# Gate spreads in a mixture-of-experts stage: products over 128 rows of weights instead of 32, the added rows zero

### What does this kernel compute?

```python
def _swiglu(x, wg, wd, wu):
    return jax.nn.silu(x @ wg.T) * (x @ wu.T) @ wd.T
...
router_logits = x @ gate_w.T
_, sel = lax.top_k(router_logits + expert_bias, TOP_K)
raw = jnp.take_along_axis(router_logits, sel, axis=-1)
rw = jax.nn.softmax(raw.astype(jnp.float32), axis=-1).astype(x.dtype)
g = jnp.zeros((T, E), x.dtype).at[jnp.arange(T)[:, None], sel].add(rw)
routed = jnp.zeros_like(x)
for e in range(E):
    routed = routed + g[:, e:e + 1] * _swiglu(x, w1[e], w2[e], w3[e])
shared = _swiglu(x, sw1, sw2, sw3)
out = (shared + routed).reshape(B, S, Hd)
```

### What does the change do?

The 16 spreads read 128 rows of `SEL` and `GT` instead of 32. Rows 32 to 127 of `GT` are set to zero by two new GpSimd memsets, 32 and 64 rows, behind the making of the half-precision identity; TensorE waits for both ahead of the first spread. With `SPREAD_ROWS = 2 * E` that branch of the program was not built before.

```diff
-            SPREAD_ROWS = 2 * E
+            SPREAD_ROWS = P
...
                                 if SPREAD_ROWS > 2 * E:
-                                    pe.wait_ge(padded_gates, 1)
+                                    pe.wait_ge(padded_gates, 2)
...
                         if SPREAD_ROWS > 2 * E:
                             pool.wait_ge(ident_made, 1)
-                            nc.gpsimd.memset(GT[2 * E:, :], 0.0).then_inc(padded_gates, 1)
+                            nc.gpsimd.memset(GT[2 * E:4 * E, :], 0.0).then_inc(padded_gates, 1)
+                            nc.gpsimd.memset(GT[4 * E:, :], 0.0).then_inc(padded_gates, 1)
```

### What did one profiled run look like?

One profiled execution on the slowest core, in us unless ns is written; L12 is line 12 of the kernel. 1 busy time (PEld: TensorE's weight loads), 2 busy tenths in 40 slices (PEclk: granted clock), 3 DMA queues, 4 the chain that ended last, 5 costly groups with the idle time before them and its releaser, 6 DMA issues. The chain is left out here.

```text
span 315.8 us, 6721 instructions; the slowest of 8 cores (308.8 to 315.8 us)
## 1 busy us (share of the span) xinstructions
PE 270.7 (86%) x2308; PEld 152.8 (48%) x2308; DVE 240.4 (76%) x571; ACT 190.1 (60%) x397; POOL 145.2 (46%) x195
## 2 busy tenths in 40 slices
PE   5588899999988999999988937867489898999996
PEld 5455355656545556465544525322374356643332
DVE  0788788989989799898897982799757724777663
ACT  1172577786775777777766725999102573546543
POOL 8346764990879808946050511455331001007661
PEclk9699699999999899999999995799789999999999
DMA  6865616437285062652400100000001100000000
GB/s 146 229 183 141 179 53 220 128 89 204 86 247 133 6 182 70 227 136 65 137 4 6 50 0 0 0 0 2 2 1 50 51 3 2 2 0 0 0 4 33
DMA packets 24420, 24.26 MB, mean 77 GB/s; under 512 B 3665, under 2 KB 22418, under 8 KB 24002
## 3 DMA queue, kind: packets, MB, share of 16 engines
q1 hardware_dynamic: 23280, 19.62, 22.3%
q0 software_dynamic: 528, 3.34, 3.1%
q10 hardware_dynamic: 578, 0.86, 1.0%
HBM read 16.33 MB, written 7.34 MB: 75 GB/s over the span
## 5 line engine op out<-in xcount | busy, mean ns | idle before, releaser
L822 DVE TENSOR_REDUCE M<-PS 128x8 f32<-128x1024 f32 x72 | 87.4, 1219 | 7.9 <-PE PS L532 6.1
L711 ACT ACTIVATE PT<-PS 128x512 f32<-128x512 f32 x144 | 82.5, 602 | 13.1 <-PE PS L551 12.4
L551 PE MATMUL PS<-QDW,KPB 97*128 97x512 f16 x144 | 55.4, 394 | 2.7 <-DMA QDW<-MT 2.0
L575 PE MATMUL PS<-PT,VR 128*25 128x128 f32 x1152 | 39.8, 280 | 0.0
L575 PEld LDWEIGHTS PS<-PT,VR 128*25 128x25 f32 x1152 | 29.4, 105 | 7.5 <-issue 4.0
L532 PE MATMUL PS<-KD,HL 32*128 32x512 f16 x144 | 28.9, 393 | 2.8 <-DVE KD L801 1.0
L982 PE MATMUL PS<-onesf 128*128 128x128 f32 x164 | 28.5, 324 | 2.0 <-DVE onesf L970 1.1
L722 ACT COPY OT<-PS 128x256 f32<-128x256 f32 x36 | 13.4, 372 | 24.4 <-PE PS L575 24.4
L1443 POOL TENSOR_TENSOR HLE<-HE,HH 128x512 f16<-128x512 f32 x15 | 17.3, 1156 | 23.1 <-ACT HH L1559 23.0
L409 POOL TENSOR_TENSOR NWT<-MV,CONST 128x4 f32<-128x4 f32 x14 | 2.9, 206 | 52.6 <-DVE MV L784 26.3
L982 PEld LDWEIGHTS PS<-onesf 128*128 128x128 f32 x164 | 24.8, 230 | 4.5 <-issue 3.3
(11 more groups left out here) (222 smaller groups left out, 597.0 us busy)
## 6 DMA issues: line engine op xcount, KB each, us to landing
k_scratch<-HL SPq DMA_DIRECT2D x27, 128.0 KB, 2.6
KPB<-k_scratch SPq DMA_DIRECT2D x9, 384.0 KB
q_scratch<-HL SPq DMA_DIRECT2D x27, 128.0 KB, 2.9
QDW<-q_scratch SPq DMA_DIRECT2D x36, 96.0 KB
w_raw<-in_w POOLq DMA_DIRECT2D x3, 1024.0 KB, 6.4
CX<-in_ctxT SPq DMA_DIRECT2D x9, 256.0 KB, 3.4
X<-in_x SPq DMA_DIRECT2D x8, 256.0 KB, 7.1
packed<-in_packed ACTq DMA_DIRECT2D x1, 581.0 KB
```

The costliest lines, as they stand in the source:

```text
L551: nc.tensor.matmul(bank[2 + g % 2], KP[u][0:MROW + 1, g, tok], QD[u][0:MROW + 1, g, :, tok], start=first, stop=True).then_inc(st_mm, 1)
L575: ins = nc.tensor.matmul(bank[4][32 * c:32 * c + VS, half * S:(half + 1) * S], values[:, start:start + VS], PT[:, b % 2, n // HG, n % HG * ...
L711: nc.scalar.activation(PT[:, b % 2, g, :], bank[2 + g % 2], ACT.Exp, scale=SCALE).then_inc(exped, 1)
L822: nc.vector.tensor_reduce(M[:, b % 2, 2 * HG * half:2 * HG * (half + 1)], PS[:, at:at + 1024].rearrange("p (h t) -> p h t", t=S), AX.X, AL ...
```

### How long did it take before?

| | |
|---|---|
| time, median of 3 runs | 317.1 us (316.67 to 317.11) |
| time of the profiled execution | 317.61 us |
| its span (slowest core, core 7) | 315.8 us |
| spans of the 8 cores | 308.8 to 315.8 us |
| TensorE busy (matmul) | 270.7 us, 86% |
| VectorE, ScalarE, GpSimd busy | 240.4, 190.1, 145.2 us |
| stage from 283.4 to 308.0 us: granted TensorE clock | 1.00 |
| in it, TensorE, VectorE, ScalarE, GpSimd busy | 24.60, 16.16, 12.87, 16.18 of 24.60 us |

### What was expected?

The prediction took TensorE to bound the experts' stage. Saving 3.1 us over 15 spread places, with memsets at about zero, gave 317.1 - 3.1 = 314.0 us, between 313.2 and 315.3; faster 0.94, same 0.04, slower 0.02.

### Did it help?

New time over old: 0.9915, so faster.

| | before | after |
|---|---|---|
| time, median of 6 runs each | 316.88 us (316.06 to 317.32) | 314.82 us (313.17 to 316.37) |
| time of the profiled execution | 317.61 us | 314.71 us |
| its span (slowest core) | 315.8 us (core 7) | 312.9 us (core 4) |
| experts' stage, start of the first product of L1509 to start of the last copy (L1582), on that core | 44.29 us | 41.26 us |

The ratio after to before is 0.9915, with a 95% interval of 0.9887 to 0.9942: faster by 0.6 to 1.1%, or 1.8 to 3.6 us. The ratios leave out executions that the chip ran in a slower state, as it did one of the six after (316.37 us) and the profiled one of the 64-row experiment. The experts' stage ran at a granted clock of 1.00 on the slowest core of every profile shown here and lasts the same on the 8 cores to 0.03 us, so its lengths can be compared.

A forecast was written before the change was run, and what follows sets the result against it.

The forecast's parts named there:

- What bounds the stage: Experts' stage: TensorE is the bound, its chain almost wholly matmuls from 268 us, no other engine until the last copy.
- Where the gaps come from: At 15 spread places: changing between 32-row and full-height tiles; both distances fall from 0.32 to 0.21 us, saving 3.1 us.
- The rival that nothing is saved: At the spreads: gap due to their wait or bank; memsets delay VectorE's router chain, giving 317.4 us; held unlikely.
- The case between, some 315 us: Experts' stage: GpSimd's low parts, about 1.17 us each, come late and keep part of the gain; held unlikely.
- The price of the memsets: Two memsets on idle GpSimd: about zero on the path, perhaps 0.1 us if they slow VectorE in the router.
- The sum: Whole kernel: 317.1 us less 3.1 us for the spreads' 15 places gives 314.0 us.

### Why was the prediction right?

**The main cause.** The kernel got faster because TensorE no longer changes the height of its weight tile 30 times in the experts' stage (from the first product of L1509 to the start of the last copy, 44.29 us before and 41.27 us after). A 32-row spread among 128-row products stood 0.32 us from each neighbour, a 128-row spread stands 0.21 to 0.22 us from them. There are 15 places with spreads (the first two stand together), and from the first spread to the end of the chain 29.27 us became 26.15 us: 3.12 us, or 0.21 us for each place.

What costs is the change and not the small product: with the 32-row spreads issued two by two, the same products took 1.16 us less.

**What bounds the stage: right.** The prediction took TensorE for the bound up to the last copy. After the change the chain of waits is still TensorE's alone, and the last 21 products still run without a break (4.65 us before, 4.55 us after; the first of them stands behind a spread). No other engine came onto the path at the quicker pace; VectorE even waits less for the spreads, 3.7 us instead of 5.9.

**Where the gaps come from: right, and now shown.** The prediction read the gaps as the price of changing tile height, from the distances between starts and from idle time until "issue" (the engine waits for nothing that the profile shows) ahead of the weight loads. It also said that weights are not loaded ahead across a change, and the loads show this: with 32 rows the load of the spread's weights started 0.31 us behind the product ahead and 0.01 us before its own product, with 128 rows it starts together with the product ahead and 0.21 us before its own. Why the load is held back no trace shows. Four runs bear the reading out. With 96 rows the spreads stand 0.22 us apart from their neighbours and the stage takes 41.33 us, nearly the 41.27 us of 128 rows. With 64 rows they stand 0.31 to 0.32 us apart and the stage takes 44.40 us, against 44.29 us before the change. With 32 rows and the spreads issued in pairs, the second of a pair follows 0.21 us behind the first, and the stage takes 43.13 us: the price belongs to the change of height and not to the small product. With the two memsets alone and 32-row spreads the stage takes 44.38 us, so no part of the gain is theirs.

The Trainium skill, "TensorEngine Tiling (Array Packing)", lists the row tilings as 128, 64 and 32 rows (Available Configurations) and says that changing the tiling mode "drains the TensorE" (Key Properties). The runs agree with the list: 64 and 32 rows pay, 96 rows do not. With the drain the trace agrees so far that neighbours move apart and the load is held back; what a change costs here is 0.1 us over the usual distance of 0.21 us, once going in and once coming out.

**The rival that nothing is saved: wrong.** It put the gap down to the spread's wait or to its own PSUM bank, and gave 317.4 us. The 96-row and 128-row spreads have the same waits on other engines and the same bank, and no gap.

**The case between, some 315 us: did not happen.** It had GpSimd's low parts of the hidden values come late at the quicker pace and keep part of the gain. The chain of waits after the change has no piece of GpSimd in it, on any core. That the measured 314.82 us is near 315 us is no sign of it: the stage lost all that was forecast but for the memsets' price.

**The price of the memsets: a little over what was forecast as the likeliest.** The sum had about zero for them, with 0.1 us as a possibility. They cost 0.09 us: GpSimd was idle, but VectorE, which was normalising for the router at that moment, was not. One of the four normalisings took 0.626 us, where all took 0.340 to 0.348 us before, and 0.09 us of that reached the path. With the memsets alone the head was longer by the same 0.09 us, so they are its cause. The Trainium skill, "SBUF — State Buffer", sections "SBUF: two separate sides" and "Who interferes with whom", says that VectorE and GpSimd share a port pair, that a VectorE instruction takes it when it runs in a mode with two ports, which `tensor_scalar` (the normalising here) can, and that whichever engine comes second "fully blocks". The trace agrees in part: the slowed normalising started at 269.44 us, 0.05 us behind the first memset, but its delay of 0.28 us is only half of that memset's 0.59 us. In which mode it ran no run here shows.

**The sum.** 3.1 us were forecast; the stage lost 3.02 us, on every core alike. The time was forecast as 314.0 us from 317.1 us and came out as 314.82 us, 2.06 us under the median of before in the same comparison (316.88 us). By the ratio, 0.9915, the gain is 2.7 us, and its interval allows 1.8 to 3.6 us, with the stage's 3.02 us inside it. The difference between 2.06 and 3.02 us is not a cost of the change that any trace shows: the stage's beginning lies between 261.4 and 268.4 us on the cores of the profiled execution before, between 264.2 and 268.6 us in the one after, so the part ahead of the stage scatters by more than the change moves. With 96 rows, whose stage is 0.06 us longer, the ratio was 0.9875 (0.9821 to 0.9929), a larger gain for a longer stage.

### What carries over to other kernels?

Where a product with few contraction rows stands among full-height ones on the engine that sets the time, look at the distances between starts on its two sides, not at its duration: 0.32 us against 0.21 us was 0.21 us for each place here. Either pad the contraction with zeros until it counts as full height (96 rows were enough, 64 were not), or issue the small products side by side, so that fewer changes remain. Here padding took 3.0 us off the stage and pairing 1.2 us. When the padding has to be written once, put it where neither its engine nor the one that it can hold up is on the way to the next result; no run here tried another place for it.

### What did the runs show of the hardware that was not expected?

- A 96-row product is as quick among 128-row ones as a 128-row one (stage 41.33 against 41.27 us), and a 64-row one as slow as a 32-row one (44.40 us with one memset, against 44.38 us for 32 rows with two).
- A memset of 32 x 512 half-precision values took GpSimd 0.59 us and the one behind it, of 64 x 512, 0.56 us. In the 96-row run the second was of 32 x 512 and took 0.56 us as well, so the number of rows did not matter. The head of the stage is 0.09 us longer with one memset or with two.
- A product with few columns of weights stands apart in the same way. The turning of the gates (L1525), with weights of 128 rows by 32 columns, started 0.31 us behind the 128 x 128 product ahead (281.56 and 281.87 us in the kernel after), and its load sat idle for 0.42 us until "issue", as the 32-row spreads' loads did. The change left it as it was (0.33 us of the chain in both), and no run varied it.
